# Feed-forward pieces between the last weight tiles, folded matrices, reordered loads

**Profiler page.** How to read it: one execution, slowest core, us unless ns; L and a number is a source line. 1 busy time by engine, 2 the same in 40 slices (tenths; PEclk the granted TensorE clock), 3 DMA queues, 4 the chain that set the end, 5 groups by cost and what they waited for, 6 DMA issues and landing times.

```text
span 609.2 us, 8594 instructions; the slowest of 8 cores (604.4 to 609.2 us)
## 1 busy us (share of the span) xinstructions
PE 530.3 (87%) x3008; PEld 253.0 (42%) x3008; DVE 484.9 (80%) x539; ACT 377.9 (62%) x320; POOL 65.5 (11%) x88
## 2 busy tenths in 40 slices
PE   2136538389999999999999999999999999999995
PEld 1125434334444444444444444444444444444442
DVE  5629846849897988888888888888888888889566
ACT  3437827676867675757585858585858585855431
POOL 3001100001101010101010101010101010101000
PEclk9999957569999999999999999999999999999999
DMA  4955885135655646455737374847464666535113
GB/s 142 285 203 191 257 200 187 65 103 169 179 173 173 192 155 203 143 178 168 225 122 237 110 223 129 235 116 231 121 225 128 217 134 212 142 135 139 70 69 138
DMA packets 81051, 102.39 MB, mean 168 GB/s; under 512 B 70322, under 2 KB 70386, under 8 KB 70898
## 3 DMA queue, kind: packets, MB, share of 16 engines
q1 hardware_dynamic: 73664, 51.91, 32.3%
q0 software_dynamic: 6992, 49.82, 22.1%
q10 hardware_dynamic: 354, 0.13, 0.1%
HBM read 52.05 MB, written 33.55 MB: 141 GB/s over the span
## 4 chain that ended last, share of the span: by engine, by line
PE 74%; DMA 9%; DVE 7%; ACT 4%; issue 4%; SPq 1%; POOL 0%; DVEq 0%; ACTq 0%; POOLq 0%
PE ffnps L577 68%; DMA wbrS<-Wbr 5%; PE zps L564 3%; PE zps L546 3%; DVE wstat L350 2%; DMA ub<-u 2%; DVE stats L372 1%; ACT wq L209 1%; SPq L162 1%; ACT q L229 1%; DVE wT L367 1%; DMA xT<-v 1%; PE tps L532 1%; DMA wcrS<-Wcr 1%; ACT xn L240 1%
## 5 line engine op out<-in xcount | busy, mean ns | idle before, releaser
L577 PE MATMUL ffnps<-wT,xT 128*128 128x512 f16 x2016 | 447.6, 382 | 1.0 <-DVE xT L401 1.0
L577 PEld LDWEIGHTS ffnps<-wT,xT 128*128 128x128 f16 x2016 | 194.3, 98 | 246.2 <-issue 20.8
L408 DVE SCALAR_TENSOR_TENSOR y<-ffnps,stats,brep 128x1024 f16<-128x1024 f32 x63 | 80.7, 1281 | 33.6 <-PE ffnps L577 33.6
L255 ACT ACTIVATE zs<-zps,stats 128x1024 f16<-128x1024 f32 x64 | 70.4, 1101 | 53.5 <-PE zps L564 49.2
L224 ACT ACTIVATE q<-ub 128x2048 f32<-128x2048 f32 x32 | 61.0, 1905 | 47.9 <-DVE stats L372 35.4
L240 ACT ACTIVATE xn<-v,stats 128x2048 f16<-128x2048 f16 x32 | 63.8, 1996 | 40.8 <-DVE zs L422 40.8
L372 DVE TENSOR_REDUCE stats<-q 128x1 f32<-128x2048 f32 x32 | 72.8, 2276 | 4.4 <-ACT q L229 4.4
L431 DVE TENSOR_TENSOR ub<-zs,ub 128x2048 f32<-128x2048 f16 x31 | 71.1, 2292 | 3.2
L229 ACT ACTIVATE q<-ub,stats 128x2048 f32<-128x2048 f32 x32 | 64.0, 2002 | 2.7
L532 PE MATMUL tps<-ident,wq 128*128 128x128 f16 x256 | 28.3, 298 | 41.1 <-DVE wq L361 35.5
L261 ACT ACTIVATE y<-y 128x2048 f16<-128x2048 f16 x31 | 59.1, 1906 | 0.8 <-DVE y L408 0.8
(11 more groups left out here) (70 smaller groups left out, 207.1 us busy)
## 6 DMA issues: line engine op xcount, KB each, us to landing
ub<-u SPq DMA_DIRECT2D x32, 1024.0 KB, 5.7
out<-ub POOLq DMA_DIRECT2D x31, 1024.0 KB, 4.2
stg<-Wff POOLq DMA_DIRECT2D x16, 1024.0 KB, 7.9
wbrS<-Wbr SPq DMA_DIRECT2D x1, 512.0 KB, 32.5
wcm<-Wcm POOLq DMA_DIRECT2D x2, 256.0 KB, 22.5
xT<-v SPq DMA_TRANSPOSE x32, 4.3
out<-ub SPq DMA_DIRECT2D x1, 512.0 KB, 2.7
out<-ub SPq DMA_DIRECT2D x2, 256.0 KB, 2.5
```

Of the source, the lines that this page charges most:

```text
L255: scalar.activation(out=zs[:, c % 2, h * 1024:(h + 1) * 1024], in_=zps[:, (c % 2) * 1024:(c % 2 + 1) * 1024], func=ACT.Identity, scale=st( ...
L408: vector.scalar_tensor_tensor(out=y16[:, c % 2, h * 1024:(h + 1) * 1024], in0=ffnps[:, h * 1024:(h + 1) * 1024], scalar=st(c, XS), in1=bre ...
L577: mm = tensor.matmul(ffnps[:, og * 512:(og + 1) * 512], xT[:, c % NX, t, :], wT[:, t, og * 512:(og + 1) * 512], start=(t == 0), stop=(t == ...
```

**Starting point.**

- time, median of 3 (lowest, highest): 613.49 us (610.61, 635.11)
- profiled execution: its time / its span: 610.75 us / 609.2 us
- spans of the 8 cores: 604.4 to 609.2 us
- TensorE busy: 530.3 us (87%)
- VectorE busy: 484.9 us (80%)
- ScalarE busy: 377.9 us (62%)
- chain that ended last, by engine: PE 74%, DMA 9%, DVE 7%, ACT 4%, issue 4%
- TensorE's granted clock, 60 to 150 us in steps of 15 us: 0.96, 0.50, 0.74, 0.60, 0.60, 1.00
- TensorE busy from 150 to 585 us: 435 of 435 us

**Computes.**

```python
xn = layernorm(u)                                  # per row of 2048
s  = butterfly(xn @ W_b_rank @ W_b_state, A) @ W_c_rank @ W_c_model + D_vec * xn
w_scale = max|weight| per output row / 127;  w_q = round(weight / w_scale)
x_scale = max|xn| per row / 127;             x_q = round(xn / x_scale)
y  = (x_q @ w_q.T) * x_scale * w_scale + bias      # 2048 -> 2048
out = u + s * silu(y)
```

**Modification.** The low-rank matrices are folded the other way: Wbs (after the butterfly) times Wcr times W_c_model becomes one matrix wcm16 of 128 rows with four matmuls and one copy, and W_b_rank is only cast to 16 bits (wbr16), so the transposes of W_b_rank go. W_b_rank is loaded from ScalarE's queue at the start, W_c_model into a row buffer, and SyncE's row loads wait for the first weight block and stand ahead of the row transposes. ScalarE alone copies each transposed weight block to wT. ffn(0, 0) and ffn(1, 0), the second into the other bank half of PSUM, are cut into pieces that stand between weight blocks 10 to 15; the first pair of row tiles gets an order of its own on each engine, and moments of one more row tile are taken in the weight stage.

```diff
         L = C - 1
         PARTS = [(0, 1024), (1024, 1536), (1536, 2048)]
 
+        ycount = lambda c, h: 2 * c + h + 1 if c >= 2 else 2 * h + c + 1
+        ybank = lambda c, h: h if c >= 2 else c
+
         zcount = lambda c, h: 4 * (c // 2) + 2 * h + c % 2 + 1
 
...
-            sync.wait_ge(sm_ld, 32)
-            sync.wait_ge(row_ld, 32)
+            sync.wait_ge(w_ld[0], 16)
             uload(0)
-            sync.dma_start(out=wbrS[:], in_=wbr_h.rearrange("(t p) n -> p t n", p=128)
-                           ).then_inc(wbr_ld, 16)
             uload(1)
+            sync.dma_start(out=ub[3][0:64, :], in_=wcm_h).then_inc(wcm_ld, 16)
+            uload(2)
             transpose(0)
             transpose(1)
-            uload(2)
+            sync.wait_ge(a_pre, 6)
             uload(3)
             sync.wait_ge(p_wt, NT)
...
             scalar.dma_start(out=wbsA[:], in_=wbs_h).then_inc(sm_ld, 16)
             scalar.dma_start(out=wcrS[:], in_=wcr_h.rearrange("(j p) n -> p j n", p=128)
                              ).then_inc(sm_ld, 16)
+            scalar.dma_start(out=wbrS[:], in_=wbr_h.rearrange("(t p) n -> p t n", p=128)
+                             ).then_inc(wbr_ld, 16)
 
             def evict(done, dst, src):
...
-                scalar.activation(out=wT[:, 8:16, oc * 128:(oc + 1) * 128],
-                                  in_=tps[:, oc % 2, 8:16, :],
+                scalar.activation(out=wT[:, :, oc * 128:(oc + 1) * 128],
+                                  in_=tps[:, oc % 2, :, :],
                                   func=ACT.Identity).then_inc(a_we, 1)
...
             evict(3, brep[:], ffnps[:])
             evict(4, wbsT[:], ffnps[:, 0:128].rearrange("p (a b) -> p a b", a=2))
-            evict(5, wsm[:], ffnps[0:64, 512:576])
+            evict(5, wsmT[:], ffnps[0:64, 512:640])
             scalar.wait_ge(d_cst, 7)
-            FIRST = {1: 0, 5: 1, 10: 2}
+            SUM = {1: 0, 3: 1, 8: 2, 14: 3}
             for oc in range(NT):
-                if oc in (1, 5, 10):
-                    msum(FIRST[oc])
-                if oc in (2, 6, 11):
-                    msquare(FIRST[oc - 1])
+                if oc in SUM:
+                    msum(SUM[oc])
+                if oc - 1 in SUM:
+                    msquare(SUM[oc - 1])
                 quant(oc)
                 if oc >= 1:
                     wevict(oc - 1)
-                    if oc <= 8:
-                        k = oc - 1
-                        if k % 2 == 0:
-                            evict(6 + k, wbrT[:], ffnps[0:64, 0:512].rearrange(
-                                "p (a b) -> p a b", a=4))
-                        else:
-                            t = 4 * (k // 2)
-                            evict(6 + k, wbr2[:, t:t + 4, :], ffnps[:, 512:768].rearrange(
-                                "p (a b) -> p a b", a=4))
+                if oc == 5:
+                    evict(6, wcm16[:], ffnps[:])
+                if oc == 7:
+                    scalar.wait_ge(wbr_ld, 16)
+                    scalar.activation(out=wbr16[:], in_=wbrS[:], func=ACT.Identity).then_inc(a_wbr, 1)
                 if oc == 10:
                     z2evict(0)
             wevict(NT - 1)
             xnorm(0)
             xnorm(1)
-            for a in range(0, C, 2):
+            zevict(0, 0)
+            zevict(1, 0)
+            moments(4)
+            zevict(0, 1)
+            zevict(1, 1)
+            silu(0)
+            z2evict(1)
+            xnorm(2)
+            xnorm(3)
+            for a in range(2, C, 2):
                 zevict(a, 0)
-                if a >= 1:
-                    silu(a - 1)
+                silu(a - 1)
                 if a + 3 < C:
                     moments(a + 3)
...
-            def wevict(oc):
-                vector.wait_ge(p_wt, oc + 1)
-                vector.tensor_copy(out=wT[:, 0:8, oc * 128:(oc + 1) * 128],
-                                   in_=tps[:, oc % 2, 0:8, :]).then_inc(d_we, 1)
-
...
 
             def yhalf(c, h):
-                vector.wait_ge(p_ffn, 2 * c + h + 1)
+                b = ybank(c, h)
+                vector.wait_ge(p_ffn, ycount(c, h))
                 if c == 0:
                     vector.wait_ge(a_wq, NT)
                 vector.scalar_tensor_tensor(out=y16[:, c % 2, h * 1024:(h + 1) * 1024],
-                                            in0=ffnps[:, h * 1024:(h + 1) * 1024],
+                                            in0=ffnps[:, b * 1024:(b + 1) * 1024],
                                             scalar=st(c, XS),
                                             in1=brep[:, h * 1024:(h + 1) * 1024],
...
                 wscale(oc)
                 if oc >= 1:
                     wback(oc - 1)
-                if oc >= 2:
-                    wevict(oc - 2)
                 if oc == 3:
                     rowmax(0)
                 if oc == 4:
                     scaled(0)
-                if oc == 7:
+                if oc == 5:
                     rowmax(1)
-                if oc == 8:
+                if oc == 6:
                     scaled(1)
                 if oc == 10:
+                    rowmax(2)
+                if oc == 11:
                     rnd(0)
                     rnd(1)
-                if oc == 12:
-                    rowmax(2)
             wback(NT - 1)
-            wevict(NT - 2)
-            wevict(NT - 1)
-            for a in range(0, C, 2):
+            yhalf(0, 0)
+            yhalf(1, 0)
+            scaled(2)
+            rowmax(3)
+            dterm(0)
+            scaled(3)
+            yhalf(0, 1)
+            rowmax(4)
+            dterm(1)
+            ssum(0)
+            ssum(1)
+            rnd(2)
+            rnd(3)
+            gate(0)
+            for a in range(2, C, 2):
                 b = a + 1
-                if a >= 1:
-                    yhalf(a - 1, 1)
+                yhalf(a - 1, 1)
                 if a + 2 < C:
                     scaled(a + 2)
-                if a >= 1:
-                    gate(a - 1)
+                gate(a - 1)
                 yhalf(a, 0)
...
             tensor.transpose(ffnps[0:128, 64:128], wbsA[:, 128:256],
                              ident[0:64, 0:64]).then_inc(p_pre, 1)
             tensor.wait_ge(a_pre, 4)
-            tensor.matmul(ffnps[0:64, 512:576], wbsT[:, 0, :], wcrS[:, 0, :],
-                          start=True, stop=False)
-            tensor.matmul(ffnps[0:64, 512:576], wbsT[:, 1, :], wcrS[:, 1, :],
-                          start=False, stop=True).then_inc(p_pre, 1)
+            for k in range(2):
+                col = 512 + 64 * k
+                tensor.matmul(ffnps[0:64, col:col + 64], wcrS[:, 0, :], wbsT[:, 0, :],
+                              start=True, stop=False)
+                mm = tensor.matmul(ffnps[0:64, col:col + 64], wcrS[:, 1, :], wbsT[:, 1, :],
+                                   start=False, stop=True)
+                if k == 1:
+                    mm.then_inc(p_pre, 1)
 
             def wtile(oc):
                 tensor.wait_ge(d_wd, oc + 1)
                 if oc >= 2:
...
                         if j == 1:
                             mm.then_inc(p_z3, 1)
 
-            def ffn(c, h):
-                tensor.wait_ge(d_rnd, c + 1)
-                if c >= 1:
-                    tensor.wait_ge(d_y, 2 * (c - 1) + h + 1)
-                for t in range(NT):
-                    for og in (2 * h, 2 * h + 1):
-                        mm = tensor.matmul(ffnps[:, og * 512:(og + 1) * 512], xT[:, c % NX, t, :],
-                                           wT[:, t, og * 512:(og + 1) * 512],
+            def ffn(c, h, t0=0, t1=NT):
+
+                if t0 == 0:
+                    tensor.wait_ge(d_rnd, c + 1)
+                    if c >= 2:
+                        tensor.wait_ge(d_y, ycount(c - 1, h) if c >= 3 else h + 3)
+                    elif h == 1:
+                        tensor.wait_ge(d_y, c + 1)
+                b = ybank(c, h)
+                for t in range(t0, t1):
+                    for k in range(2):
+                        mm = tensor.matmul(ffnps[:, (2 * b + k) * 512:(2 * b + k + 1) * 512],
+                                           xT[:, c % NX, t, :],
+                                           wT[:, t, (2 * h + k) * 512:(2 * h + k + 1) * 512],
                                            start=(t == 0), stop=(t == NT - 1))
-                        if t == NT - 1 and og == 2 * h + 1:
+                        if t == NT - 1 and k == 1:
                             mm.then_inc(p_ffn, 1)
 
-            for oc in range(8):
+            wtile(0)
+            wtile(1)
+            wtile(2)
+
+            tensor.wait_ge(a_pre, 5)
+            tensor.wait_ge(wcm_ld, 16)
+            for og in range(4):
+                mm = tensor.matmul(ffnps[:, og * 512:(og + 1) * 512], wsmT[:],
+                                   ub[3][0:64, og * 512:(og + 1) * 512], start=True, stop=True)
+                if og == 3:
+                    mm.then_inc(p_pre, 1)
```

(87 more changed lines are left out.)

**Effect.** Change in run time: -3.3%.

The changed kernel takes 592.81 us (median of 4, 591.33 to 594.39) where the kernel before took 614.56 beside it; the ratio is 0.9667, with a 95% interval of 0.9609 to 0.9725. A few executions ran longer (635.11 us of the kernel before is one): medians count them, ratios and intervals leave them out, and without it the kernel before has a median of 613.49 us here. The profiled execution has a span of 589.8 us on its slowest core; the eight cores lie between 582.6 and 589.8, 586.3 in the mean, against 607.0 before.

What follows compares the result with a forecast made beforehand. It took the start of the second pair of row tiles as decisive: ScalarE's 86 us from 20, with 6 of stalls, end at 112; 18 more give 130 instead of 153.6, so 23 come off: 590 us, between 583 and 603.

Steps and rivals of the forecast that it cites:

- W_b_rank no longer holds the weight stage: Weight stage: the load of W_b_rank, landed only at 38.8 us before, was forecast to stop holding it; no separate gain given.
- ScalarE then sets the stage: Weight stage: ScalarE's 86 us of work from near 20 us, plus 6 us of stalls, were to end it at 112.
- Behind the weights 18 us remain, and ffn(1, 0) is worth 7: Between weight stage and second pair: 16 us counted, 18 allowed; ffn(1, 0), a half of 7.0 us, moves into TensorE's idle time.
- What the argument named only as a risk: Weight stage: ScalarE's in-order moments wait for row loads; one such load had already cost 12.5 us.
- The rival, row loads behind the first weight block and pieces at half clock: Weight stage: waiting moments and delayed transposes eat 20 us, time near 609 us; no chance of its own given.
- The steady part is left as it was: From 154 us on: TensorE runs feed-forward products without a gap, and the change was to leave that unchanged.
- The sum: Whole kernel: second pair starts at 130 instead of 153.6 us, 23 us come off, time 590 us.

**Why the prediction was right.**

The main cause of the shorter time is the order of the loads and of the first row tiles' work, not who evicts or how the matrices are folded. With W_b_rank loaded early and nothing else changed, the kernel before fell from 611.3 to 601.5 us. With the row loads ahead of the row transposes and the moments earlier as well it took 596.2, and its last weight block was transposed at 104.5 us in the mean of the cores, as in the changed kernel (104.8; 120.4 before). The second cause is ffn(1, 0), the first half of the second row tile's product, in TensorE's idle time: put back behind the weights, it costs the changed kernel 10.0 us (602.8). These two sum to more than the whole gain, 15.1 + 10.0 against some 20 us; the other parts of the change and a crowded DMA stretch (5.3 us, below) take the difference back.

- **W_b_rank no longer holds the weight stage.** Right. TensorE waited 10.9 us for it; alone it is worth 9.8 us.
- **ScalarE then sets the stage: 86 us of its work from 20 us on, 6 of stalls, end at 112 us.** On the profiled core it went from 17.4 to 108.1 us (the last eviction started at 106.25 and took 1.88), 79.5 us busy and 11.3 idle. The end was nearly right by luck: the work was put 6.5 us too high and the stalls 5.3 too low. The reason is not borne out as the only limit: with half of every eviction given back to VectorE, some 14 us less for ScalarE, the last weight block started 1.7 us earlier (mean of four cores) and the time was 591.7 us, the same. What sets the stage once the loads are in order stayed open. What the argument named only as a risk was itself a gain: ScalarE's 12.5 us wait for the third row tile's load, which stood behind two row transposes in SyncE's queue, went. In the stage one wait of 5.9 us for the first row tile is left.
- **Behind the weights 18 us remain, and ffn(1, 0) is worth 7.** It took 19.3 us (108.1 to 127.4), 2.5 of them TensorE's wait for a transposed row. Moving ffn(1, 0) was worth 10, because the pieces also bring TensorE out of the stage at full clock: granted 1.00 between 104 and 114 us, against 0.50 without them, where the matmuls behind the stage took 2.5 us longer. The Trainium skill ("TensorE: Matmul & The Clock Gate", section "Loop structure matters more than you think") says that the loop nest determines whether matmuls stay warm; the two traces agree, with those two numbers.
- **The rival, row loads behind the first weight block and pieces at half clock.** The first piece was slow (10 matmuls in 4.12 us), but later ones of 10 took 2.32, and the wait for the first row load cost 5.9 us. It did not come to 20.
- **The steady part is left as it was.** This is the step that failed. From the second pair to the end a core needs 455.6 us where nothing delays it; the changed kernel's cores need 455.7 to 462.4. TensorE waits there for the transposes of row tiles 4 and 5, which land after as much as 15.8 us on the slowest core, where the kernel before had 4.3 to 4.6: the two first stores and a row load now run beside them. On that core the wait is 4.05 us, and 2.6 more go because the granted clock falls to 0.50 behind it. With those two stores cut to 64 columns the transposes landed in at most 7.7 us, every core was back to 455.7 to 457.2, and the time fell to 587.5. The Trainium skill ("DMA: Bandwidth & Descriptors", section "Issuing engines are not separate DMA queues") says that DMAs of all engines run on the same 16 DMA engines and interleave; the runs agree: SyncE's transposes took up to 16.6 us beside GpSimd's two stores and a row load, and at most 7.7 with the stores cut short.
- **The sum.** On the profiled core 26.1 us were won up to the second pair where 23 were forecast, and 6.7 given back behind it where none was; in the mean of the eight cores it was 23.6 and 3.0. That 590 came so close to 592.8 is in part luck: on the slowest core, which sets the time, the two errors go against each other.

The folding and the first pair's new order were not isolated. The changed kernel with ffn(1, 0) put back behind took 6.5 us more than the kernel before with only the loads and rows early (602.8 against 596.2). About 2 us of that lie before the second pair (138.3 against 136.5 us in the mean of the cores) and up to 6 behind it on the slowest core, in the crowded stretch (462.5 against 456.9 us from there to the end). What costs the 2 us was not tested.

**What to carry to other kernels.**

Before engines are relieved, look at which load stands behind what in each in-order queue: two moved loads and earlier moments gave 15 us with no work saved. When a start is pulled forward, follow the DMA transfers that it brings together; the price here came 40 us behind the last moved matmul, on transposes for which TensorE had not waited in that place before. A short wait can cost more than itself: 4.05 us became 6.6, because TensorE ran at half clock behind it. Work put into an engine's idle time can be worth more than its own duration (10.0 us here for matmuls of 7.1), if the engine then starts the next stage at full clock.

**What the hardware showed unexpectedly.**

Row transposes by DMA (0.5 MB in 16 bits) landed after 4.3 us in the kernel before and after 10.6 to 16.6 us at worst beside two stores and a row load, while the stretch moved only 178 GB/s at a DMA share of 0.99; another stretch at the same share moved 341 GB/s.

The granted clock and the durations do not always tell the same. In the changed kernel it reads 1.00 from 15 to 90 us, yet a weight block's 16 transposes took 1.86 us at 70 us and 1.06 at 91 us, behind two pieces of feed-forward matmuls:

```profile
69.90 1.86 PE L547 MATMUL tps<-ident,wq 128*128 128x128 f16 x16 [4.49 <-DVE wq L369]
...
91.09 1.06 PE L547 MATMUL tps<-ident,wq 128*128 128x128 f16 x16
```

Evicting 128x2048 from PSUM in one ScalarE instruction took 1.87 us and in two halves on two engines 1.02 and 0.68, and the kernel's time was the same either way.
